# q and k reach the score layout by copies inside SBUF, the first tiles are reordered, and GpSimd waits behind two-operand work

## The chip, the cores and the metric

One Trainium2 chip, 8 cores. Each core computes two of the 16 images, with the same program and nothing exchanged. The metric is the device time of the slowest core in microseconds. Before the change it is 388.72 us, the median of 2 runs (388.38 to 389.06).

## The reference

The input is x, 16 images of 96 channels and 32x32 pixels. Two blocks follow each other, each a residual around a group norm (32 groups of 3 channels, no weights):

```
x = x + mamba_block(group_norm(x))       # L0
x = x + attention_block(group_norm(x))   # L1
```

L0 runs a 3x3 convolution (96 to 32 channels, the same weights) on the image, on the image mirrored in columns and on the image mirrored in rows: three branches. Each is normalised over its 32 channels and goes as a sequence of 1024 positions through a Mamba layer with 64 inner channels and 16 states:

```
xm, z = in_proj(u);  xc = silu(causal_conv4(xm));  dt = softplus(...)
h[t] = exp(dt[t] * A) * h[t-1] + dt[t] * xc[t] * B[t]      # 64 x 16 states
y[t] = sum_s h[t] * C[t] + xc[t] * D;   out = out_proj(y * silu(z))
```

The three outputs are joined to 96 channels, normalised and projected. L1 is neighbourhood attention in three branches of two heads of 16 channels, with windows 3, 5 and 7 and dilations 1, 2 and 3; each branch adds a relative position bias, takes the softmax over its window, weighs v, and a final projection joins the branches. All is float32.

## The kernel before, in words

The program writes the order of each engine's work out by hand: `schedule()` (line 144) fills one list per engine (`WORK`), and every engine runs through its own list, waiting on semaphores for what it needs. `put` appends; `at(slot, ..., lag)` puts work beside tile or pair number `slot` (TensorE at `slot`, the others `lag` slots later); `finish` empties a slot. Queues are in order, SP's too, which issues all the DMAs in the body.

**Startup.** TensorE runs 12 matmuls on zeros (`WARM`, lines 902 to 904), then turns the convolution's weights (`center_taps`, line 917, whose result VectorE copies in `turn_taps`), then convolves image 0 (line 955). Image 1's convolution is spread behind the first tiles. A convolution half ends in a square with bias on ScalarE (L1186 is the helper line of all ScalarE work), the same with bias and no square on VectorE (`conv_dve`, line 1482), a variance matmul (line 966), a root on ScalarE and a product (`xhat`, line 1487). `flip` writes the branch's sequence to xseq; a DMA `xn4` (line 829) copies it four times with a shift, for the matmuls `in_x` and `in_z` (line 998). `join_weights` scales and joins small weights.

**Tiles.** A branch of an image is a unit, 6 per core. A unit has 8 tiles of 8 inner channels x 16 states = 128 partitions and 1024 positions, 48 tiles in all. Per tile TensorE spreads dt and dt*x to the 128 rows in PSUM (`decay` line 1052, `input` line 1032; line 898 for the first three tiles), ScalarE takes the exponential, VectorE multiplies the input by B (line 1545) and runs the scan (line 1552), GpSimd multiplies the state by C (line 1685), and TensorE sums over the states (`sum`, line 1070; the first sum waits for the bank of image 1's convolution). The next unit's softplus (lines 1509 to 1523) and the splitting of dt and dt*x in three bf16 parts (`hi`, `rest`, `mid`, `lo`) run between the tiles. The silu of z (`silu_z`) needs another table of ScalarE and comes with two table loads; the first three units' silu come together. The front banks of PSUM are used in turn, so that a matmul waits until the reader of the one before it in that bank is done.

**Between the blocks.** `first_result` (line 720) adds L0's result to xin, `astats`, `agmean`, `agvar` make the second group norm, and `order` writes the normalised image in the order of each branch's windows; `order2` (line 740) is branch 2's part, 9 pieces in three groups. `qk` (line 1107) makes q and k, 96 rows each in the order branch, head, channel.

**Handoff.** q and k are split in three bf16 parts (`ahi`, `arest`, `amid`, `alo`). The scores want, for each of 6 groups (branch and head), 6 slots of 16 channels stacked on 96 partitions, with the parts of q and k so paired that one bf16 matmul sums the six products. So each part is stored to DRAM by SP (line 872) and, after a wait for that store, loaded into its slots (line 883), one DMA of 192 KB per slot: 16 partitions x 6 groups x 2 KB. The slots of each part stand in `RUNS`.

**Attention.** 25 pairs per image (a pair is a block of queries for two heads). For each: scores (line 1132), bias and maximum on VectorE (1598), exponential and sum on ScalarE, reciprocal on VectorE (1605), product on GpSimd (1712), transposes (1150), copies out, and the product with v (1173), which lag some pairs. Image 1's order, q, k, parts and v run between image 0's pairs.

## Time and profile before

| | |
|---|---|
| median of 2 runs | 388.72 us |
| profiled execution | 390.66 us, its span 388.9 us |
| cores of that execution | 379.9 to 388.9 us; the page is core 0's, the slowest |
| mean granted TensorE clock | 0.82 to 0.87 of full |
| TensorE / VectorE / ScalarE / GpSimd busy | 300.9 / 293.5 / 210.1 / 190.9 us |
| chain that ended last | TensorE 37%, VectorE 28%, issue 16%, DMA 10%, ScalarE 4% |
| DMAs | 27.58 MB; loads of the parts land after 5.7 us (median), shift copies (xn) after 6.6 us |

The page cuts the span in 40 slices of 9.7 us and gives each engine's busy share as a digit. A busy TensorE is not one at its peak. An idle stretch of an engine is put down to what released it. Idle time of an engine costs only where the chain runs through it. PE is TensorE, PEld its weight loads, DVE VectorE, ACT ScalarE, POOL GpSimd, SPq SP's DMA issues.

### The profile page before, as it was taken

The numbers are of one execution on the slowest core, as the hardware profiler recorded it, in microseconds if no ns is written. First come the engines' busy times: TensorE is split into PE (matmuls) and PEld (weight loads), VectorE is DVE, ScalarE is ACT, GpSimd is POOL, SyncE is SP. The second block draws the span as 40 slices with busy tenths as digits, with TensorE's granted clock in tenths as the row PEclk, the third lists the DMA queues.
The fourth block names the chain that finished last, engine by engine and source line by source line (L and its number), as shares of the span: only waits on it lengthen the run. The fifth ranks groups of instructions, "written<-read, shape, count | busy, mean of one in ns | idle before, by whom it ended". The sixth has DMA issues, their size and how long they took to land.

```text
span 388.9 us, 4824 instructions; the slowest of 8 cores (379.9 to 388.9 us)
## 1 busy us (share of the span) xinstructions
PE 300.9 (77%) x1520; PEld 119.8 (31%) x1520; DVE 293.5 (75%) x540; ACT 210.1 (54%) x445; POOL 190.9 (49%) x161
## 2 busy tenths in 40 slices
PE   8799997976667788678776972778845798778884
PEld 3433332321101111111111310111435457665562
DVE  4323248986899999999999899998533758756884
ACT  1113566449776834665654551525613878856691
POOL 1200012596369869748756674656511465433460
PEclk9699999997969867767888695558995589967999
DMA  7768640732065224402500620000792008900101
GB/s 190 159 42 79 84 86 21 190 117 63 0 89 158 65 32 122 103 2 62 141 0 14 140 51 0 1 0 20 143 177 25 2 24 165 174 11 1 42 3 40
DMA packets 17595, 27.58 MB, mean 71 GB/s; under 512 B 3198, under 2 KB 10576, under 8 KB 17570
## 3 DMA queue, kind: packets, MB, share of 16 engines
q1 hardware_dynamic: 17426, 26.88, 34.8%
q10 hardware_dynamic: 144, 0.39, 0.4%
q8 instruction: 12, 0.20, 0.2%
q14 instruction: 13, 0.11, 0.1%
HBM read 16.64 MB, written 5.93 MB: 58 GB/s over the span
## 4 chain that ended last, share of the span: by engine, by line
PE 37%; DVE 28%; issue 16%; DMA 10%; ACT 4%; SPq 2%; POOL 1%; DVEq 0%; ACTq 0%
DVE hs L1552 9%; PE psum L955 7%; DMA parts_scratch<-parts 6%; DVE hs L1545 6%; PE psum L1070 3%; PE psum L1150 3%; PE psum L1032 2%; DMA qk_st<-parts_scratch 2%; PE psum L1107 2%; PE psum L1052 2%; PE psum L1173 2%; PE psum L904 2%; PE psum L978 2%; DVE stack L1598 2%; PE psum L1132 2%
## 5 line engine op out<-in xcount | busy, mean ns | idle before, releaser
L1685 POOL TENSOR_TENSOR hs<-hs,arena 128x1024 f32<-128x1024 f32 x47 | 111.4, 2370 | 68.4 <-DVE hs L1552 36.1
L1552 DVE TENSOR_TENSOR_SCAN hs<-psum,hs 128x1024 f32<-128x1024 f32 x48 | 109.2, 2277 | 0.0
L1186 ACT ACTIVATE psum<-psum,a_col 128x1024 f32<-128x1024 f32 x48 | 52.0, 1083 | 73.7 <-PE psum L1052 67.1
L1545 DVE TENSOR_TENSOR hs<-psum,arena 128x1024 f32<-128x1024 f32 x48 | 58.2, 1212 | 14.4 <-PE psum L1032 9.4
L1712 POOL TENSOR_TENSOR stack<-stack,rden 128x384 f32<-128x384 f32 (+4 forms) x50 | 35.2, 707 | 53.3 <-DVE rden L1605 53.3
L1186 ACT ACTIVATE stack<-stack,mx 128x192 f32<-128x192 f32 (+4 forms) x100 | 41.2, 414 | 20.9 <-DVE mx L1598 20.8
L1052 PE MATMUL psum<-stack,pick_dt 96*128 96x512 bf16 x90 | 34.5, 473 | 22.1 <-DVE hs L1552 22.0
L1032 PE MATMUL psum<-stack,pick_dt 96*128 96x512 bf16 x90 | 35.1, 480 | 17.1 <-DVE hs L1545 15.3
L1598 DVE CUSTOM_DVE_ANT_0 stack<-psum,bias 128x192 f32<-128x192 f32 (+4 forms) x100 | 27.2, 307 | 17.7 <-PE psum L1132 17.4
L1070 PE MATMUL psum<-hs,consts 128*32 128x512 f32 x192 | 36.0, 813 | 2.6 <-DVE early L1482 2.0
L955 PE MATMUL psum<-early 96*96 96x512 f32 x72 | 35.9, 638 | 2.0 <-DVE early L1470 2.0
L1150 PE MATMUL psum<-consts,stack 128*96 128x128 f32 (+4 forms) x164 | 30.1, 305 | 2.0 <-POOL stack L1712 0.7
L712 DVE COPY xz<-psum 96x512 f32<-96x512 f32 (+1 forms) x32 | 21.8, 681 | 5.4 <-PE psum L1150 5.2
L1052 PEld LDWEIGHTS psum<-stack,pick_dt 96*128 96x128 bf16 x90 | 6.9, 107 | 59.9 <-DVE hs L1552 39.2
L1032 PEld LDWEIGHTS psum<-stack,pick_dt 96*128 96x128 bf16 x90 | 6.5, 105 | 57.9 <-DVE hs L1545 34.1
L763 POOL TENSOR_TENSOR hs<-hs,part 128x512 f32<-128x512 f32 x1 | 1.2, 1152 | 44.3 <-ACT part L1186 44.3
L1150 PEld LDWEIGHTS psum<-consts,stack 128*96 128x96 f32 (+4 forms) x164 | 20.0, 148 | 4.0 <-POOL stack L1712 2.1
L1186 ACT ACTIVATION_READ_ACCUMULATOR stack<-stack,mx 128x1 f32 (+3 forms) x100 | 18.8, 188 | 0.0
L955 PEld LDWEIGHTS psum<-early 96*96 96x96 f32 x72 | 11.8, 174 | 21.5 <-issue 19.0
L1116 PEld LDWEIGHTS psum<-wts,early 96*80 96x80 f32 (+4 forms) x164 | 16.7, 178 | 3.2 <-ACT arena L1186 1.4
L1116 PE MATMUL psum<-wts,early 96*80 96x32 f32 (+4 forms) x164 | 17.0, 257 | 0.9 <-ACT arena L1186 0.9
L1132 PE MATMUL psum<-qk_st 96*128 96x192 bf16 (+4 forms) x50 | 9.1, 277 | 10.6 <-DMA qk_st<-parts_scratch 9.1
(174 smaller groups left out, 498.6 us busy)
## 6 DMA issues: line engine op xcount, KB each, us to landing
arena<-bc_scratch SPq DMA_DIRECT2D x10, 512.0 KB
stack<-part SPq DMA_DIRECT2D x24, 192.0 KB, 3.9
parts_scratch<-parts SPq DMA_DIRECT2D x12, 192.0 KB, 5.2
qk_st<-parts_scratch SPq DMA_DIRECT2D x12, 192.0 KB, 5.7
hs<-parts_scratch SPq DMA_DIRECT2D x12, 192.0 KB, 5.9
xn<-xseq SPq DMA_DIRECT2D x4, 512.0 KB, 6.6
xin<-in_x SPq DMA_DIRECT2D x2, 384.0 KB, 7.6
out<-xin SPq DMA_DIRECT2D x4, 192.0 KB, 2.1
```

What stands on the lines that cost most here:

```text
L955: i = nc.tensor.matmul(conv_ps[I][h][0:C, :], conv_w[:, tap, :], xpad[:, I, y0 + h * H // 2:y0 + (h + 1) * H // 2, x0:x0 + W], start=tap = ...
L1032: i = nc.tensor.matmul(dx_ps[:, columns(h)], pick_dt[:, t // 2, :], stack[:, v, 1, 2 * h + t % 2, :], start=True, stop=True)
L1052: i = nc.tensor.matmul(dt_ps[T % 2][:, columns(h)], pick_dt[:, t // 2, :], stack[:, U % 2, 0, 2 * h + t % 2, :], start=True, stop=True)
L1070: i = nc.tensor.matmul(y_ps[o:o + CB, :], sum_states[:, m, :], hs[:, (U * TILES + 2 * m + g) % RING, columns(h)], start=m == 0, stop=m == ...
L1116: m = nc.tensor.matmul(front[0:nk, index * CB:(index + 1) * CB], positions(xg[:, br, :], br, i, c), v_w[:, br, :], start=True, stop=True)
L1150: m = nc.tensor.transpose(pt_ps[0:nk, bank(I, p), o:o + nq], sc[0:nq, ring(I, p), h, at:at + nk], ident[0:nq, 0:nq])
L1186: return nc.scalar.activation(out, in_, func, **k)
L1545: tt(hs[:, T % RING, :], dx_ps, bc[:, v, 0, :], ALU.mult).then_inc(u_done, 1)
L1552: nc.vector.tensor_tensor_scan(state, dt_ps[T % 2], state, 0.0, ALU.mult, ALU.add).then_inc(scan_done, 1)
L1598: nc.vector.tensor_tensor_reduce(sc[0:nq, r, h, 0:nk], s_ps[0:nq, bank(I, p), h * SEG:h * SEG + nk], bias(br, i, h), -1.0, 3e38, ALU.add, ...
L1685: tt(state, state, bc[:, v, 1, :], ALU.mult).then_inc(hc_done, 1)
L1712: tt(e, e, rden[0:nq, r, :].rearrange("p (h o) -> p h o", o=1).to_broadcast([nq, HEADS, nk]), ALU.mult).then_inc(norm_done, 1)
```

## The change

- **Handoff.** The stores to DRAM and the loads from it are gone. Each part goes straight from `parts` to its slots, one copy per slot and branch: 32 source rows of 2 KB to 16 partitions x 2 heads. For the rows to fall right, the columns of the q and k weights are permuted so that the head is innermost: six copies and one back on GpSimd at startup (`select`). The q and k bias comes permuted by three small DMAs. Waits on `part_stored` become waits on `qk_loaded`, 72 DMAs in all.
- **First tiles.** On TensorE dt(0) goes ahead of in_z(1), two taps of image 1's convolution go behind the first input. `rest(0,1)` and `scan(0,0)` follow tile 0 directly. in_z(3), var(1,1), xhat(1,1), the residuals, image 1's flips and the shift copies go two to four tiles down. silu_z is spread over four units. For image 1 the bias after the convolution runs on ScalarE, not VectorE.
- **GpSimd.** Its products of tiles 39 and 40 wait for x1 and for the second group norm's variance. Branch 2's order moves from VectorE to GpSimd for image 1, and its last third for image 0 to ScalarE.
- **Startup.** The 12 warming matmuls and their memset are gone.

```diff
-QK_LOADS = 2 * SLOTS
+QK_LOADS = 2 * SLOTS * NBR
-WARM = 6
...
-    put(("in_x01", 0), conv(1, 0, 0, 1), ("in_x", 0), ("in_x", 1), ("in_z", 0), ("in_z", 1), conv(1, 0, 1, 3), ("dt", 0), ("dt", 1), ("bc", 0, 0),
-        ("bc", 0, 1), ("bc", 1), ("bc", 0, 2), ("bc", 0, 3), conv(1, 0, 3, 6), ("decay", 0, 0), ("input", 0, 0), on=("pe",))
+    put(("in_x01", 0), conv(1, 0, 0, 1), ("in_x", 0), ("in_x", 1), ("in_z", 0), ("dt", 0), ("in_z", 1), ("dt", 1), ("bc", 0, 0),
+        ("bc", 0, 1), ("bc", 1), conv(1, 0, 1, 4), ("bc", 0, 2), ("bc", 0, 3), ("decay", 0, 0), ("input", 0, 0), conv(1, 0, 4, 6), on=("pe",))
...
-            at(first + 3 + (n == 3), ("in_z", n))
+            at(first + 3 + 3 * (n == 3), ("in_z", n))
-            at(first + 6, ("silu_table",), *(("silu_z", U) for U in (range(3) if n == 2 else (n,))), lag=0)
+            at(first + 6, ("silu_table",), *(("silu_z", U) for U in ((0,), (1, 2), (3, 4), (5,))[n - 2]), lag=0)
...
-            at(max(first - 6, 9), ("xn4", n), lag=0)
+            at(max(first - 6, 11), ("xn4", n), lag=0)
...
-    at(6, ("var", 1, 1))
-    at(8, ("xhat", 1, 1), lag=0)
+    at(8, ("var", 1, 1))
+    at(10, ("xhat", 1, 1), lag=0)
...
-    at(6, ("residual", 0), lag=0)
-    at(8, ("residual", 1), lag=0)
+    at(8, ("residual", 0), lag=0)
+    at(12, ("residual", 1), lag=0)
...
-        at(9 + br, ("flip", 1, br, None), lag=0)
+        at(11 + br, ("flip", 1, br, None), lag=0)
...
-        if T:
+        if T == 0:
+            put(("rest", 0, 1), ("scan", 0, 0))
+        elif T > 1:
             put(("scan", *divmod(T - 1, TILES)))
...
+    out[39], out[40] = ("x1", 0), ("gv", 0)
...
             if item[0] == "order":
-                return item[1] == 0 and item[3] < 2
+                return item[3] < 2 or item[1] > 0
...
-                    sp.dma_start(parts_dram[f, m], parts[:, f, m, :]).then_inc(part_stored[f][m], 16)
                 elif name == "qk_load":
                     I, f, m = item[1:]
-                    sp.wait_ge(part_stored[f][m], 16 * (I + 1))
+                    sp.wait_ge((a_hi_done, a_mid_done, a_lo_done)[m][f], I + 1)
...
-                        sp.dma_start(qk_st[I][slot * HD:(slot + 1) * HD, f, :, :],
-                                     parts_dram[f, m].rearrange("(g d) t -> d g t", d=HD)).then_inc(qk_loaded, 16)
+                        for br in range(NBR):
+                            sp.dma_start(qk_st[I][slot * HD:(slot + 1) * HD, f, br * HEADS:(br + 1) * HEADS, :],
+                                         parts[rows_of(br), f, m, :]).then_inc(qk_loaded, 16)
...
-            pe.wait_ge(warm, 1)
-            for n in range(WARM):
-                nc.tensor.matmul(fronts[1][0:C, :], ys[:, 0:C], ys[:, 0:HALF], start=True, stop=True)
...
+                    if I:
+                        A(hc[:, I, columns(h)], conv_ps[I][h][0:C, :], ACT.Identity, bias=conv_b[:, :]).then_inc(conv_copied, 1)
...
+                    pool.wait_ge(select_done, 1)
+                    for f in range(2):
+                        for b in range(NBR):
+                            src = qk_w[:, f, rows_of(b)].rearrange("p (h d) -> p d h", h=HEADS)
+                            m = nc.gpsimd.tensor_copy(qk_turned[:, f, rows_of(b)].rearrange("p (d h) -> p d h", h=HEADS), src)
+                    m.then_inc(select_done, 1)
+                    pool.wait_ge(select_done, 2)
+                    nc.gpsimd.tensor_copy(qk_w, qk_turned).then_inc(select_done, 1)
...
+                        if part_name == "x1":
+                            pool.wait_ge(x1_ready, 2)
+                        elif part_name == "gv":
+                            pool.wait_ge(a_gv_done, 1)
```

## Rows read from the trace of the kernel before

**Rows 1.** The page, 40 slices: busy tenths of VectorE.

```profile
DVE  4323248986899999999999899998533758756884
```

**Rows 2.** The chain in order of time: start us, us, what.

```profile
273.49 5.41 DMA parts_scratch<-parts
...
286.75 8.72 DMA qk_st<-parts_scratch
...
338.77 3.38 DMA hs<-parts_scratch
```

**Rows 3.** Waits: who for whom, us in total, times, longest.

```profile
PE psum L1132 <- DMA qk_st<-parts_scratch: 9.1, 1, 9.1
...
PE psum L1132 <- DMA hs<-parts_scratch: 3.6, 1, 3.6
```

**Rows 4.** Timeline of SP: start, us, engine, line, what.

```profile
269.78 0.35 SPq L872 DMA_DIRECT2D parts_scratch<-parts  x1
...
317.01 5.82 SPq L872 DMA_DIRECT2D parts_scratch<-parts  x3
```

**Rows 5.** Lines 883 and 849: ns of one issue, least/median/most.

```profile
L883 SPq DMA_DIRECT2D qk_st<-parts_scratch x12: 303/428/714, 271.8 to 286.7; - x12
L849 SPq DMA_DIRECT2D stack<-part x24: 600/634/1605, 65.9 to 221.6; - x24
```

**Rows 6.** Stretches: busy by engine, then PEclk, DMA share, GB/s.

```profile
190.00:191.00 1.00, 0.81 (x6) 0.29 (x10) 1.00 (x2) 0.98 (x2) 0.79 (x1) 0.91 1.07 284
290.00:292.00 2.00, 0.00 (x0) 0.00 (x0) 0.00 (x0) 0.00 (x0) 0.00 (x0) 0.50 1.08 130
```

**Rows 7.** Timeline of VectorE, lines 1401 and 720.

```profile
22.24 0.15 DVE L1401 TENSOR_TENSOR small<-small 96x1 f32<-96x1 f32 x1
232.66 2.36 DVE L720 TENSOR_TENSOR xin<-ys,xin 96x512 f32<-96x512 f32 x1
240.21 2.19 DVE L1401 TENSOR_TENSOR small<-small 96x1 f32<-96x1 f32 x1
284.98 1.00 DVE L720 TENSOR_TENSOR xin<-ys,xin 96x512 f32<-96x512 f32 x1
```

**Rows 8.** Timeline of VectorE, line 740, of image 0 and 1.

```profile
253.61 3.68 DVE L740 TENSOR_SCALAR early<-xin,small 96x110 f32<-96x110 f32 x3
301.39 1.10 DVE L740 TENSOR_SCALAR early<-xin,small 96x121 f32<-96x121 f32 x3
```

**Rows 9.** Groups by form: busy us, mean ns of one, idle before.

```profile
L740 POOL TENSOR_SCALAR early<-xin,small 96x121 f32<-96x121 f32 x4 | 1.9, 486 | 0.0
```

**Rows 10.** Timeline ahead of tiles 0 and 1.

```profile
54.22 2.82 PE L955 MATMUL psum<-early 96*96 96x512 f32 x6
61.52 1.23 DVE L1545 TENSOR_TENSOR hs<-psum,arena 128x1024 f32<-128x1024 f32 x1 [0.63 <-PE psum L898]
```

**Rows 11.** Timeline: tile 6, the variance matmul, tile 8.

```profile
87.25 1.23 DVE L1545 TENSOR_TENSOR hs<-psum,arena 128x1024 f32<-128x1024 f32 x1 [1.34 <-PE psum L1070]
92.39 2.02 PE L966 MATMUL psum<-sq,consts 96*96 96x512 f32 x2 [3.25 <-ACT xz L1186]
98.20 1.23 DVE L1545 TENSOR_TENSOR hs<-psum,arena 128x1024 f32<-128x1024 f32 x1 [4.21 <-PE psum L1032]
```

**Rows 12.** Startup: two timeline rows, then a stretch as in rows 6.

```profile
1.45 7.88 PE L904 MATMUL psum<-ys 96*96 96x512 f32 x12 [1.45 <-DVE ys L1384]
9.35 3.42 PE L917 MATMUL psum<-consts,hs 32*96 32x32 f32 x18
18.00:20.00 2.00, 2.00 (x3) 0.57 (x3) 0.00 (x0) 0.00 (x0) 0.00 (x0) 0.50 0.64 149
```

**Rows 13.** Page, groups: GpSimd's first part work and the idle before.

```profile
L763 POOL TENSOR_TENSOR hs<-hs,part 128x512 f32<-128x512 f32 x1 | 1.2, 1152 | 44.3 <-ACT part L1186 44.3
```

**Rows 14.** Stretches of line 1712: GpSimd busy and count, PEclk, DMA.

```profile
305.00:310.00 5.00, 2.56 (x3) 0.50 0.00 0
335.00:340.00 5.00, 2.65 (x4) 1.00 0.87 153
```

More of the change, by code:

```diff
@@ L189, in schedule @@
     put(("select",), ("rest", 0, 0), ("lo", 0, 0), on=("pool",))
-    at(0, ("bc", 0, 3), ("mid", 0, 0), ("rest", 0, 1), ("mid", 0, 1), ("sp_exp", 1), ("sp_log", 1), ("lo", 0, 1), ("stack", 0), lag=0)
+    at(0, ("bc", 0, 3), ("mid", 0, 0), ("mid", 0, 1), ("sp_exp", 1), ("sp_log", 1), ("lo", 0, 1), ("stack", 0), lag=0)
     for n in range(1, UNITS):
@@ L533, in program @@
         conv_ready = sem("conv_ready")
-        warm = sem("warm")
         select_done = sem("select_done")
@@ L557, in program @@
         conv_dve = sem("conv_dve")
+        conv_copied = sem("conv_copied")
         rstd_done = sem("rstd_done")
@@ L603, in program @@
         a_lo_done = [sem(f"{x}_lo_done") for x in "qk"]
-        part_stored = [[sem(f"{x}_{m}_stored") for m in PARTS] for x in "qk"]
         qk_loaded = sem("qk_loaded")
@@ L636, in program @@
         select = raw_tile(128, DIRECT, 128)
+        qk_turned = raw_tile(C, 2, C)
+        qkv_b = raw_tile(C, 2)
         bc_w0 = raw_tile(128, 2 * 128).rearrange("p (n o s) -> p n o s", n=2, o=D8)
@@ L739, in order2 @@
                 at = sum(CLASS2[n][2] for n in range(c))
-                m = ops.tensor_scalar(xg[:, 2, at:at + a * b].rearrange("p (h w) -> p h w", h=a), v, sm(I, 19), sm(I, 20), ALU.mult, ALU.add)
+                dst = xg[:, 2, at:at + a * b].rearrange("p (h w) -> p h w", h=a)
+                if ops:
+                    m = ops.tensor_scalar(dst, v, sm(I, 19), sm(I, 20), ALU.mult, ALU.add)
+                else:
+                    m = nc.scalar.activation(dst, v, ACT.Identity, scale=sm(I, 19), bias=sm(I, 20))
             m.then_inc(xg_done2, len(classes))
@@ L781, in _ @@
                     sp.dma_start(dst[rows_of(U)], io["weights"][WEIGHT_AT[name]].rearrange("(c t) o -> c t o", t=TAPS)).then_inc(rest_loaded, 16)
+            for b in range(NBR):
+                sp.dma_start(qkv_b[rows_of(b)], io["weights"][WEIGHT_AT["qkv_b"]][rows_of(b), 0:2].rearrange("(h d) f -> d h f", h=HEADS)).then_inc(rest_loaded, 16)
             for U in range(2):
@@ L923, in _ @@
                 elif name == "join_weights":
-                    pe.wait_ge(rest_loaded, 16 * 8)
+                    pe.wait_ge(rest_loaded, 16 * 11)
                     for h in range(2):
@@ L1063, in _ @@
                     if T == 1:
-                        pe.wait_ge(conv_act, 2 * B)
-                        pe.wait_ge(conv_dve, 2 * B)
+                        pe.wait_ge(conv_copied, 2)
                     for g in range(2):
@@ L1104, in _ @@
                     pe.wait_ge(xg_done, 2 * (I + 1))
+                    pe.wait_ge(select_done, 3)
                     pe.wait_ge(xg_done2, len(CLASS2) * (I + 1))
@@ L1322, in _ @@
                     A(s, s, ACT.Exp, scale=-0.5).then_inc(rstd2_done, 1)
+                elif name == "order" and item[2] == 2 and not by_pool(item):
+                    order2(act, None, *item[1::2])
                 elif name == "order" and item[2] in (0, 1):
@@ L1430, in join_weights @@
             def join_weights():
-                dve.wait_ge(rest_loaded, 16 * 8)
+                dve.wait_ge(rest_loaded, 16 * 11)
                 nc.vector.tensor_copy(pick_dt[:, :, :].rearrange("p k c -> p (k c)"), rest[:, 0:TAPS * 128])
@@ L1435, in join_weights @@
                 tt(in_x0, in_x0, taps0, ALU.mult)
-                nc.vector.tensor_scalar(q_b[:, 0:1], w["qkv_b"][:, 0:1], HD ** -0.5, None, ALU.mult)
-                nc.vector.tensor_copy(q_b[:, 1:2], w["qkv_b"][:, 1:2])
+                nc.vector.tensor_scalar(q_b[:, 0:1], qkv_b[:, 0:1], HD ** -0.5, None, ALU.mult)
+                nc.vector.tensor_copy(q_b[:, 1:2], qkv_b[:, 1:2])
                 nc.vector.tensor_scalar(d_diag[:, :], ident, w["d_par"], None, ALU.mult)
@@ L1477, in _ @@
                     join_weights()
-                elif name == "conv" and item[4] == CONV_TAPS:
+                elif name == "conv" and item[1] == 0 and item[4] == CONV_TAPS:
                     I, h = item[1:3]
@@ L1485, in _ @@
                     dve.wait_ge(rstd_done, 2 * I + h + 1)
-                    dve.wait_ge(conv_dve, 2 * I + h + 1)
+                    if I:
+                        dve.wait_ge(conv_copied, h + 1)
+                    else:
+                        dve.wait_ge(conv_dve, h + 1)
                     tt(hc[:, I, columns(h)], hc[:, I, columns(h)], sq[:, columns(h)], ALU.mult).then_inc(xh_done, 1)
@@ L1582, in _ @@
                     statistics(I, xin[:, I, :], 12, a_bst_done, a_mv_done)
-                elif name == "order" and item[2] == 2 and not by_pool(item):
-                    order2(dve, nc.vector, *item[1::2])
                 elif name in ("arest", "alo") and item[2]:
@@ L1645, in _ @@
                     m.then_inc(select_done, 1)
+                    pool.wait_ge(select_done, 1)
+                    for f in range(2):
+                        for b in range(NBR):
+                            src = qk_w[:, f, rows_of(b)].rearrange("p (h d) -> p d h", h=HEADS)
[3 more added lines that the diff above has]
+                    nc.gpsimd.tensor_copy(qk_w, qk_turned).then_inc(select_done, 1)
                 elif name == "rest" and by_pool(item):
```

17 lines of the change are left out of this document (5 added, 12 removed).

## The prediction, as put on record before the result

> **What bounds the kernel now.** I read the page's 40 slices first. VectorE is 80 to 90% busy and more from about 58 to 233 us [rows 1]: there the kernel runs two VectorE passes per tile, 48 tiles long, and whatever leaves VectorE's queue or fills a hole in it shortens the kernel. Then I read the chain that ended last. After the tiles it is made of DMAs: the parts of k go out to DRAM in 5.41 us and the rest in as much again, the last load takes 8.72 us, and the first score matmul starts behind it at 295.5; the same happens for the second image, ending 338.77 + 3.38 = 342.15 [rows 2]. The list of waits says how much of that is standstill: TensorE waits 9.1 us for the first set (from 286.4) and 3.6 us for the second [rows 3]. The other seven cores show the same two waits, so this is the structure of the program and not one core's bad luck. The timeline then gives the small stalls priced below.
>
> **Handoff of q and k.** Removed: 12 stores (192 KB each) and the wait for them to land. Replaced: 24 loads of 192 KB become 72 copies of 64 KB, 36 for each image, same bytes, same destinations of 16 partitions. What can set the end is the issue on SP's queue or the data rate.
> Issue: a 96-row load took 0.43 us of SP (median), the nearest other SBUF to SBUF copy, with more and smaller pieces, 0.63 [rows 5]. A new copy has 32 pieces of 2 KB, so 0.43 is the nearer row: 36 x 0.43 = 15.5 us.
> Rate: with nothing but loads to 16 partitions in flight the DMA engines are saturated (share 1.08) at 130 GB/s; the copies that fill 96 partitions ran at 284 GB/s [rows 6]. The slow ones have another source too (DRAM, not SBUF), but I put the difference to the narrow destination, the cautious reading, and the new copies keep that: 65.5 KB / 130 = 0.50 us each. That is above the issue price, so I take 0.50 per copy, 0.43 and 0.63 as ends. The total is 36 x 0.50 = 18.0 us.
> A rule of the Trainium skill speaks against the change: "SBUF — State Buffer", section "Door 1: The DMA port swizzle", says a DMA's bandwidth follows the number of ports that its partitions reach, and that 16 partitions reach 4 of 16 and get 104 to 109 GB/s. An estimate by it is 0.60 to 0.63 us a copy. The trace agrees in kind, and its number is 130.
> First image: copies can start where the first store did, 269.8 [rows 4]. k's first part is ready at 273.5 [rows 2], before the nine copies of q's first part are through (4.5 us), so nothing starves. End 269.8 + 18.0 + 1 to land = 288.8, say 289.5 with the odd gap, against 295.5: **-6.0** (0.43: -8, no more, as TensorE has other work until 286.4 and VectorE a little longer; 0.63: -2.0).
> Second image: start 317.0 [rows 4], k's first part about 7 us later, end at 317.0 + 18.0 + 1 = 336, before TensorE asks for it at 338.6. The whole wait goes: **-3.6** (0.63: end 340.7, -1.5). Nothing is queued behind these copies on SP but the stores of the output.
>
> **GpSimd behind two-operand work.** Where a GpSimd product runs, VectorE instructions that read two SBUF operands stretch: the sum into xin took 2.36 us at 232.66 and 1.00 at 284.98; a 96x1 product took 2.19 us at 240.21 and 0.16 at 22.24 [rows 7]. The two new waits hold GpSimd's products of tiles 39 and 40 until these are over. Saving 1.36 + 2.03 = **-3.4**. GpSimd is held up for some 2 us twice. Behind it wait only the state sums of TensorE, which lag five tiles, and GpSimd, 49% busy, waits for VectorE ahead of nearly every product, so it catches up. Cost 0; without that slack it would be 2 us.
>
> **order on branch 2.** The first image's third group leaves VectorE (3.68 us at 253.61 [rows 8]) for ScalarE, where three pieces of some 0.5 us go ahead of the decay of tile 44. So the next tile moves 3.6 us up, but its scan waits for the later decay: I give it **-2.3** (-3.6 to -1). In the second image nine pieces in three groups of 1.10 to 1.31 us leave VectorE [rows 8] for GpSimd, where one takes 0.49 us [rows 9]: 9 x 0.49 = 4.4 us over three pairs of 2 us, beside one product of at most 0.8 us per pair. It fits. VectorE gets back 3.5 us, but ScalarE and TensorE at half clock are as late: **-1.5** (0 to -3.5).
>
> **New order of the first tiles.** Four terms.
> (a) TensorE computes dt(0) before in_z(1), and two conv taps (2 of the 3 in 2.82 us [rows 10]) go behind the first input. TensorE's queue was the last to arrive at tile 0, so up to 1.9 us, less 0.7 of waiting on ScalarE's read of in_x: **-1.2** (-0.5 to -1.9).
> (b) scan(0,0) fills the hole of 0.63 us ahead of tile 1 [rows 10]: **-0.6**.
> (c) The bias of the second image's conv goes to ScalarE, straight behind its square (0.67 us each). VectorE loses 2 x 0.74 us; for the second one the state sum starts earlier too, and the 1.34 us that tile 6 waited [rows 11] shrinks: **-0.7** and **-1.2**.
> (d) At 92.39 the variance matmul sat on TensorE's queue waiting for ScalarE (two table loads, three silu and one in_x between), and decay 7 and input 8 sat behind it; VectorE idled 4.21 us at 98.20 [rows 11]. The variance goes two tiles down, two of the three silu go to a later unit. The next to ask ScalarE is dt(2), one tile on, when in_x is long read. Late next is decay 7 on ScalarE, behind the table load, at about 93.7, under VectorE's tile 8. **-4.0**.
> Against it: flips and the shift copy of branch 0 of the second image go two tiles down while in_x(3) stays at tile 13. A shift copy takes 6.6 us to land (median of the page), the slack is 7 to 8 us: **+0.7** (0 to 1.5).
>
> **Startup.** The 12 warming matmuls (7.88 us) go. They end at 9.3 us, and 18 small tap matmuls follow in 3.42 us at full clock; the first convolutions run at half clock (0.50) all the same [rows 12]. So the warming buys only the taps. Without it these run at 1.2 GHz instead of 2.4: up to +3.4, started 0.3 earlier; both bounds are -0.3 and +3.1. I take **+2.5**, since VectorE's turning of the taps waits for all 18. The seven GpSimd copies that permute the weights cost nothing: GpSimd stands idle for 44.3 us after its own constants [rows 13]. If they were late they would hold up qk at 258 only. Three small DMAs more on SP (3 x 0.43) delay loads with over 10 us in hand: 0.
>
> **Sum.** -6.0 - 3.6 - 3.4 - 2.3 - 1.5 - 1.2 - 0.6 - 1.9 - 4.0 + 0.7 + 2.5 = **-21.3**. The profiled execution took 390.7 us (span 388.9), so 369.4 for its like; it lies 1.9 above the median of the runs, 388.7, which makes **367.5 us**.
>
> **Rivals.**
> *The narrow copies are slower than the loads (0.63 us each).* For it: the narrowest destination, and a source of 32 rows too. Against it: 130 GB/s with the same destinations. The handoffs give -2.0 and -1.5 instead of -9.6: 373.6 us. By the port rule of the Trainium skill's page "SBUF — State Buffer" it would be this case. Chance 0.17.
> *The tiles give it back.* The stall at 98.20 goes to another place in TensorE's queue (the shift copy for in_x(3), or dt(2)). VectorE's idle then stays 4 us and more: 372 us. For it: TensorE's queue is in order and everything shifted is dense. Against it: VectorE has no other hole over 2 us. Chance 0.12.
> *TensorE keeps its clock.* In the first pairs the granted clock was 0.50 after the 9 us standstill and pairs went at 3 in 5 us; at 1.00 they went at 4 in 5 us [rows 14]. If the shorter gap leaves the clock up, 9 pairs save 0.5 us each: 363 us. Against it: after the taps and a gap of only 2 us the clock was 0.50 as well [rows 12]. Chance 0.15.
> *Slower.* If both ends of a copy, 32 source rows and 16 destination rows, take their time one after the other, a copy costs twice the load's share, 1.0 us, and 36 of them 36 us. The handoffs then end 11.3 and 11.8 us later than now instead of 9.6 earlier: 400 us. It decides from 0.84 us a copy (72 copies against 48.9 us of room and the other 11.7 us). For it: no row shows this form. Against it: the other SBUF to SBUF copies are the fastest DMAs of the trace. Chance 0.03.
> *The ordering of GpSimd does nothing*, because some other GpSimd instruction meets the same two: +3.4, 371 us. Chance 0.03.
>
> **From the cases to the numbers.** The forecast has 0.50, at 367.5, and its own range is 363 to 372 from the ends of the terms. The range 361 to 376 takes in all rivals but the slower one and the outer parts of two more, some 0.2 in all. Two per cent, about what a measurement of this kernel can tell from no change, is 381 and 396.5: faster 0.94, within 0.03 (copies at 0.75 us or so), slower 0.03.
>
> **What would show it.** 36 copies in about 18 us with TensorE's wait for qk_st under 4 us and none for hs; the product at tile 40 at 0.16 us; no idle over 2 us ahead of tile 8; the taps at 6 to 7 us instead of 3.4; clock of the first pairs still 0.50. Wrong would be: copies over 0.6 us each, or a VectorE idle of 4 us elsewhere in the tiles.

## The result: 392.6 us, no faster than before

The changed kernel takes 392.61 us (median of 23 executions, 389.48 to 396.17), the kernel before, on the same chips, 389.09 (22 executions). The ratio is 1.0085, with a 95% interval of 1.006 to 1.011. So it is some 3 us slower, and outside the forecast's range of 361 to 376. The profiled execution took 393.9 us, its span is 392.1 on core 0 (382.4 to 392.1 over the cores). Rows below are of core 0 unless another is named, in both kernels, so that like is laid beside like. Medians are over all executions; ratios and their intervals leave out the executions in which some cores ran slower at a lower granted clock.

**The page** of the changed kernel, 40 slices: VectorE's busy tenths, the granted clock, the DMA engines' busy share.

```profile
DVE  4323158497998059999999999997831546848884
PEclk9999999999685569796886799666995579969999
DMA  7569650474008501540160044000332003320101
```

In [rows 1] VectorE reads 8 and 9 in nearly every slice of the tiles. Here there are a dip to 4 in the eighth slice (69 to 78 us) and a hole, 8-0-5, in slices 13 to 15 (118 to 147 us). Where it begins the DMA row reads 8 and 5. The list of waits says how much VectorE stood ahead of the tile product (us in total, times, longest):

```profile
DVE hs L1551 <- PE psum L1032: 22.6, 5, 11.0
```

Before, that wait was 9.4 us in all and 4.2 at most, the 4.21 of [rows 11]. It is gone as forecast, and one of 11.0 has come.

**Where the time went**, by the start of the products of each tile (after minus before, core 0):

| stretch | change, us | what |
|---|---|---|
| start to tile 0 | -0.3 | warming gone, dt(0) earlier |
| tile 0 to 2 | -1.1 | scan(0,0) in the hole, conv bias |
| tile 2 to 3 | **+4.5** | stall A |
| tile 3 to 7 | +0.6 | |
| tile 7 to 8 | -4.3 | the variance stall |
| tile 8 to 14 | +0.1 | |
| tile 14 to 16 | **+15.3** | stall B |
| tile 16 to 37 | -1.4 | |
| tile 37 to 47 | -7.7 | GpSimd's two waits, order on ScalarE |
| tile 47 to the first score | +0.1 | handoff of image 0 |
| first score to the second image's | +1.1 | handoff of image 1 |
| from there to the end | -3.7 | |

They add up to +3.2, the difference of the spans. The last row is the pairs of the second image. There the clock was 0.50 from 355 to 360 us before, and after the change 1.00 from 355 us on; no step of the change aims there, and over the eight cores this stretch took 42.8 to 46.9 us before and 42.9 to 46.2 after.

Core 0 is the slowest core, and four entries are larger or smaller there than elsewhere. From the start to tile 0 the median of the cores gained 2.2 us, not 0.3. From tile 14 to 16 the cores took 15.5 to 21.9 us, against 6.6 to 7.8 before: core 0 lost the most (15.3), the median core about 10. From tile 45 to 47 three cores lost 1.1 to 1.5 us and the other five gained 0.4 to 1.1. The two handoff rows are +0.5 and +0.3 by the medians of the cores. The entries of stall A (+4.5 to +5.3), of the variance (-4.3) and of tiles 39 to 42 (-3.2 to -4.3) are alike on all eight.

**Stall A, tile 3.** Timeline (start, us, engine, line, what, idle ahead and what ended it):

```profile
67.12 2.35 POOL L1702 TENSOR_TENSOR hs<-hs,arena 128x1024 f32<-128x1024 f32 x1 [2.24 <-DVE arena L1524]
69.43 1.15 POOL L778 TENSOR_TENSOR part<-hs,part 128x512 bf16<-128x512 f32 x1
70.61 2.67 SPq L860 DMA_DIRECT2D stack<-part  x4
...
75.74 0.59 PE L1032 MATMUL psum<-stack,pick_dt 96*128 96x512 bf16 x2 [3.14 <-DMA stack<-part]
76.37 1.23 DVE L1551 TENSOR_TENSOR hs<-psum,arena 128x1024 f32<-128x1024 f32 x1 [5.16 <-PE psum L1032]
```

`("scan", 0, 0)` moved up in the list of every engine, GpSimd's too. There it is the product of tile 0 (L1702), which starts only at 67.12, behind VectorE's scan, and runs 2.35 us, and lo(0,1) (L778) now stands behind it. lo(0,1) is the last input of the stack copy. Before, both lo's ran back to back and the copy was issued at 65.87; now it is 70.61, and tile 3 stands 5.16 us.

**Stall B, tiles 15 and 16.** The same view:

```profile
110.05 0.59 SPq L864 DMA_DIRECT2D bc_scratch<-bc_raw  x1
115.39 1.28 SPq L872 DMA_DIRECT2D arena<-bc_scratch  x2
116.71 5.48 SPq L840 DMA_DIRECT2D xn<-xseq  x2
123.03 8.47 SPq L860 DMA_DIRECT2D stack<-part  x4
...
131.82 1.98 PE L998 MATMUL psum<-xn,in_xw 128*64 128x512 f32 x4 [9.54 <-DMA xn<-xseq]
...
137.36 1.22 DVE L1551 TENSOR_TENSOR hs<-psum,arena 128x1024 f32<-128x1024 f32 x1 [11.03 <-PE psum L1032]
138.98 1.97 PE L998 MATMUL psum<-xn,wts 128*64 128x512 f32 x4 [1.66 <-ACT xz L1186]
144.84 1.22 DVE L1551 TENSOR_TENSOR hs<-psum,arena 128x1024 f32<-128x1024 f32 x1 [4.06 <-PE psum L1032]
```

Two orders meet. On SP's queue the shift copy of in_x(3) (L840, 0.5 MB) is now behind bc_load(2) (L872, twice 0.5 MB), which itself waits on SP for bc_store to land. Before, it left at 106.94, ahead of both. So it is issued ten microseconds later, behind 1 MB, and the second shift copy and the stack copy (0.75 MB) follow at once. The stretches (busy and count by engine, then clock, DMA share, GB/s) show the DMA engines at 162 to 165 GB/s all through; 2.75 MB are due in one go:

```profile
118.00:122.00 4.00, 3.59 (x12) 0.46 (x12) 4.00 (x4) 3.29 (x4) 4.00 (x4) 0.50 0.90 165
122.00:126.00 4.00, 0.28 (x1) 0.00 (x0) 4.00 (x4) 1.94 (x2) 3.93 (x4) 0.50 0.96 162
126.00:130.00 4.00, 0.00 (x0) 0.00 (x0) 0.33 (x1) 0.00 (x0) 2.68 (x2) 0.50 0.83 162
```

In_x(3) sits in TensorE's queue ahead of decay 15, so all engines stand. The 6.6 us for a shift copy to land, on which the forecast built, is a median over the four copies of the kernel before (6.3 to 7.1); in this stretch the median of the two is 13.4.

**The handoff.** The issues of line 887 (ns least/median/most), with the time to landing of both images' copies:

```profile
L887 SPq DMA_DIRECT2D qk_st<-parts x36: 589/592/2132, 275.2 to 299.0; - x36
...
DMA to landing us min/median/max: 2.2/2.2/3.8
```

A stretch of it, and the timeline of SP and of the first matmul on each image's set:

```profile
276.00:282.00 6.00, 4.37 (x30) 1.06 (x28) 4.45 (x6) 3.86 (x4) 4.83 (x3) 1.00 0.40 98
```

```profile
275.22 24.36 SPq L887 DMA_DIRECT2D qk_st<-parts  x36
...
301.26 0.77 PE L1132 MATMUL psum<-qk_st 96*128 96x192 bf16 x4 [9.21 <-DMA qk_st<-parts]
...
349.06 0.50 PE L1132 MATMUL psum<-hs 96*128 96x192 bf16 x2 [4.68 <-DMA hs<-parts]
```

36 copies take 24.36 us of SP, 0.68 us each, and 26.0 pass from the first issue to the first score; before it was 25.7 (269.78 to 295.52). A copy lands 2.2 us after its issue, at the median as at the least, and the DMA engines are 0.40 busy: in general nothing queues behind the issue. TensorE's waits are 9.2 and 4.7 us, against 9.1 and 3.6 in [rows 3].

### The profile page after: what moved, and what is told of

Same layout as the page of the kernel before. It is cut to its first block, busy times and chain, and to the rows that moved or that the text cites. A ratio compares the mean times of both kernels' runs of the same rounds, so it can differ in the third digit from the quotient of the medians.

```text
span 392.1 us, 4852 instructions; the slowest of 8 cores (382.4 to 392.1 us)
## 1 busy us (share of the span) xinstructions
PE 288.8 (74%) x1508; PEld 113.8 (29%) x1508; DVE 280.3 (71%) x525; ACT 212.4 (54%) x450; POOL 195.2 (50%) x177
## 4 chain that ended last, share of the span: by engine, by line
PE 32%; DVE 22%; issue 14%; SPq 12%; DMA 10%; ACT 5%; POOL 2%; ACTq 0%; DVEq 0%; POOLq 0%
SPq L887 11%; DVE hs L1558 9%; PE psum L955 8%; DVE hs L1551 5%; DMA xn<-xseq 4%; PE psum L1052 3%; DMA stack<-part 2%; PE psum L1069 2%; PE psum L1150 2%; PE psum L978 2%; PE psum L1173 2%; PE psum L1032 2%; DMA xin<-in_x 2%; DVE stack L1602 2%; PE psum L1107 2%
## 5 line engine op out<-in xcount | busy, mean ns | idle before, releaser
L1702 POOL TENSOR_TENSOR hs<-hs,arena 128x1024 f32<-128x1024 f32 x47 | 111.3, 2368 | 74.7 <-DVE hs L1558 33.3
L1052 PE MATMUL psum<-stack,pick_dt 96*128 96x512 bf16 x90 | 33.9, 466 | 25.7 <-DVE hs L1558 25.7
L1032 PE MATMUL psum<-stack,pick_dt 96*128 96x512 bf16 x90 | 33.8, 465 | 14.9 <-DVE hs L1551 10.5
L955 PE MATMUL psum<-early 96*96 96x512 f32 x72 | 38.2, 673 | 1.9 <-DVE early L1473 1.9
L1069 PE MATMUL psum<-hs,consts 128*32 128x512 f32 x192 | 34.8, 787 | 1.8 <-ACT early L1186 1.0
L1150 PE MATMUL psum<-consts,stack 128*96 128x128 f32 (+4 forms) x164 | 29.1, 297 | 2.2 <-POOL stack L1729 0.7
L772 POOL TENSOR_TENSOR hs<-hs,part 128x512 f32<-128x512 f32 x1 | 1.2, 1155 | 42.9 <-ACT part L1186 42.9
L1186 ACT ACTIVATE part<-arena 128x512 bf16<-128x512 f32 x20 | 12.1, 623 | 8.9 <-DVE arena L1529 3.9
```

The lines of the kernel that those rows point to most:

```text
L955: i = nc.tensor.matmul(conv_ps[I][h][0:C, :], conv_w[:, tap, :], xpad[:, I, y0 + h * H // 2:y0 + (h + 1) * H // 2, x0:x0 + W], start=tap = ...
L1032: i = nc.tensor.matmul(dx_ps[:, columns(h)], pick_dt[:, t // 2, :], stack[:, v, 1, 2 * h + t % 2, :], start=True, stop=True)
L1052: i = nc.tensor.matmul(dt_ps[T % 2][:, columns(h)], pick_dt[:, t // 2, :], stack[:, U % 2, 0, 2 * h + t % 2, :], start=True, stop=True)
L1069: i = nc.tensor.matmul(y_ps[o:o + CB, :], sum_states[:, m, :], hs[:, (U * TILES + 2 * m + g) % RING, columns(h)], start=m == 0, stop=m == ...
L1150: m = nc.tensor.transpose(pt_ps[0:nk, bank(I, p), o:o + nq], sc[0:nq, ring(I, p), h, at:at + nk], ident[0:nq, 0:nq])
L1186: return nc.scalar.activation(out, in_, func, **k)
```

## Experiments

All are compared with the kernel before on the same chip; "385 (0.99)" is the median with the ratio to it.

**Flips and shift copies put back.**

```diff
-            at(max(first - 6, 11), ("xn4", n), lag=0)
+            at(max(first - 6, 9), ("xn4", n), lag=0)
-        at(11 + br, ("flip", 1, br, None), lag=0)
+        at(9 + br, ("flip", 1, br, None), lag=0)
```

> The changed kernel with one thing undone: the flips of the second image's branches and the shift copies of in_x go back from tiles 11 to 13 to tiles 9 to 11, so that the shift copy for in_x(3) is on the DMA queue ahead of bc_load(2) and its 1 MB again. Theory (the forecast's step 'flips and shift copy, +0.7' was the one that failed): the standstill ahead of tiles 15 and 16, 15.3 us on core 0, goes whole: 392.6 - 15.3 = 377 us (374 to 380), VectorE's idle ahead of tile 15 under 1 us. Rival 1, the copy is late for another reason (VectorE's xhat(1,1), two tiles later too, feeds the flip): idle stays 5 us and more, 385 us or over. Rival 2, the tiles get the time back but the pairs lose it: idle gone, total over 384.

Measured: 389.05 us, 1.0002 (0.997 to 1.003). Tile 15 came in time (3.3 us after tile 14), but tile 16 stood, and the total fell by 3.5 us where 15 were expected. Neither the theory's number nor rival 1 fits. Part of the miss is the 15.3 itself, which was core 0's: from tile 14 to 16 the cores now took 11.6 to 12.9 us, some 5 less than in the changed kernel by the medians. What was left at tile 16 is taken up below.

**lo(0,1) ahead of GpSimd's product of tile 0.**

```diff
         if T == 0:
-            put(("rest", 0, 1), ("scan", 0, 0))
+            put(("rest", 0, 1), ("scan", 0, 0), on=("sp", "pe", "act", "dve"))
+            put(("rest", 0, 1), on=("pool",))
+        elif T == 1:
+            put(("scan", 0, 0), on=("pool",))
```

> The changed kernel with one thing undone: on GpSimd alone the product of tile 0 stands behind lo(0,1) again, as before; VectorE keeps scan(0,0) ahead of tile 1. Theory: lo(0,1) on GpSimd waited behind the product, the product for the scan, and so the stack copy of unit 0 was issued 4.7 us later, and tile 3 stood 5.2 us: undone, tile 3 moves 4.5 us up and the total is 392.6 - 4.5 = 388 us (386.5 to 389.5). Rival: TensorE meets the next wait there (the copy lands late anyway), or what follows (tiles 15, 16) absorbs it: 391 to 393.

Measured: 388.08 us, 0.9971 (0.994 to 1.000): -4.5 against the changed kernel, as expected. In the timeline the stack copy leaves at 65.68 and tile 3's idle is down from 5.16 to 1.47:

```profile
65.68 2.67 SPq L863 DMA_DIRECT2D stack<-part  x4
...
72.38 1.22 DVE L1554 TENSOR_TENSOR hs<-psum,arena 128x1024 f32<-128x1024 f32 x1 [1.47 <-PE psum L1035]
```

**Both.**

> Both undone at once, the rest of the change kept. Theory: the two standstills are independent, 15.3 + 4.5 = 19.8 us: 373 us (370 to 376); what is left of the forecast of 367.5 is the handoff of q and k, whose 9.6 us did not come. Rival: they are the same slack seen twice (the later one is set by bc_load, whose wait follows the tiles): no better than the flips alone, 376 to 378.

Measured: 383.12 us, 0.9841 (0.977 to 0.991). The gains do not replace each other (388.08 and 389.05 alone), so the rival's reason falls, but it is 10 us short of the theory. Its timeline, core 0:

```profile
105.05 1.24 ACT L1189 ACTIVATE xseq<-early,wts 32x1024 f32<-32x1024 f32 x1 [5.22 <-DVE early L1496]
...
107.79 0.60 SPq L867 DMA_DIRECT2D bc_scratch<-bc_raw  x1
...
115.26 1.28 SPq L875 DMA_DIRECT2D arena<-bc_scratch  x2
118.17 2.70 SPq L863 DMA_DIRECT2D stack<-part  x4
...
123.97 1.08 PE L1001 MATMUL psum<-xn,wts 128*64 128x512 f32 x4 [2.92 <-ACT xz L1189]
...
128.97 0.83 PE L1035 MATMUL psum<-stack,pick_dt 96*128 96x512 bf16 x2 [2.39 <-DMA stack<-part]
...
129.89 1.22 DVE L1554 TENSOR_TENSOR hs<-psum,arena 128x1024 f32<-128x1024 f32 x1 [5.11 <-PE psum L1035]
```

Tile 8 started 6.5 us earlier than before (91.69 against 98.20), but bc_load(2) left at 115.26, only 0.6 earlier (115.87). The first row says why: the flip stands 5.22 us on ScalarE for xhat(1,1) (VectorE, tile 10 since the variance moved), and the copy of bc(2) that bc_store needs is queued behind the flip. The stack copy then runs behind bc_load's 1 MB. And in_z(3), which the change put behind in_x(3), waits 2.92 us for ScalarE.

**SP's order alone:** the shift copy of in_x(3) ahead of bc_load(2), flips left where the change put them.

```diff
-        if n > 2:
+        if n > 3:
             at(max(first - 6, 11), ("xn4", n), lag=0)
...
+        if n == 2:
+            at(11, ("xn4", 3), lag=0)
         at(first + TILES + 3 if n > 1 else 1, ("bc_load", n), lag=0)
```

> The changed kernel with nothing but SP's order altered: the shift copy of in_x(3) is issued ahead of bc_load(2) (1 MB); flips stay at tiles 11 to 13. Theory A (it is the place behind the 1 MB that made the shift copy take 13.4 us to land): the copy is issued at 113.4 instead of 116.7 and lands in 7 us, tile 15 stands about 1 us instead of 11, the stack copy of unit 2 becomes the last to arrive at tile 16; the total falls by 4 to 8 us from 392.6. Theory B (the flips' lateness as such): 391 to 393. The run with the flips put back gained only 3.5 us where 15.3 was expected, because tile 16 then waited for the stack copy: the same is expected here.

Measured: 384.70 us, 0.9900 (0.984 to 0.996). -7.9, the upper end: theory A. One line of order on one queue gives back most of stall B, and more than the flips put back did: tiles 14 to 16 take 9.1 to 10.5 us over the cores, where the changed kernel took 15.5 to 21.9 and the kernel before 6.6 to 7.8. By the medians of the cores that is 7.8 us, as much as the total gained.

**0.5 MB out of the way** (to the kernel with both orders put back).

```diff
-            at(max(first - 6, 9), ("xn4", n), lag=0)
+            at({3: 9, 4: 15, 5: 18}[n], ("xn4", n), lag=0)
```

> The kernel with both orders put back (383.1 us), and the shift copy for in_x(4), which is not needed before tile 21, moved from tile 10 to tile 15, behind the stack copy of unit 2. Theory: what stands tile 16 still 6.4 us is the DMA engines' own load (bc_store, 0.5 MB shift copies twice, 1 MB bc_load, 0.75 MB stack copy, all due by tile 16): 0.5 MB less in that stretch is 3 to 4.5 us, total 379 to 380. Rival: the stack copy is slow by itself (its form) or waits for a part: total 382.5 to 384 and the idle ahead of tile 16 stays 5 to 6 us.

Measured: 383.57 us, 0.9869 (0.981 to 0.993), no gain. TensorE at tile 16, in the timeline:

```profile
130.26 1.01 PE L1035 MATMUL psum<-stack,pick_dt 96*128 96x512 bf16 x2 [3.40 <-DMA stack<-part]
```

The theory falls: 0.5 MB less in the stretch gains nothing. bc_load is issued at 115.70 here, 2.6 us ahead of the stack copy as in the run above; that it sets the arrival is likely by this order, and the next run bears on it.

**Nothing behind the flip:** lo(0,1) ahead, and SP's order as above, flips at 11 to 13.

> The changed kernel with GpSimd's lo(0,1) back ahead of its product of tile 0, and the shift copy of in_x(3) issued ahead of bc_load(2), flips left at tiles 11 to 13. Theory: with the flips put back to tile 9 ScalarE's flip stood 5.2 us waiting for xhat(1,1) (VectorE, tile 10), and the copy of bc(2) and with it bc_store and bc_load behind it; with the flips at 11 bc_load(2) is not held by that, the idle ahead of tile 16 shrinks from 6.3 to 2 to 4 us: 379 to 381, better than the 383.1 of both orders put back. Rival: the DMA engines' load alone sets tile 16 (1 MB, then 0.75 MB): 383 to 384.5.

Measured: 377.40 us, 0.9721 (0.967 to 0.977), 5.7 less than with both orders put back (4.7 by the ratios). The only difference is that the flips and shift copies stand one to two tiles lower, the copy of in_x(3) ahead of bc_load(2) in both. In the timeline bc_load(2) leaves 4.1 us earlier and tile 16 stands 2.71 instead of 5.11:

```profile
111.18 3.01 SPq L877 DMA_DIRECT2D arena<-bc_scratch  x2
...
128.04 1.23 DVE L1556 TENSOR_TENSOR hs<-psum,arena 128x1024 f32<-128x1024 f32 x1 [2.71 <-PE psum L1037]
```

**in_z(3) back at tile 12** (to the kernel with both orders put back).

```diff
-            at(first + 3 + 3 * (n == 3), ("in_z", n))
+            at(first + 3 + (n == 3), ("in_z", n))
```

> The kernel with both orders put back (flips at tiles 9 to 11, lo(0,1) ahead; 383.1 us), and in_z(3) back from tile 14 to tile 12, ahead of in_x(3) on TensorE's queue. Theory: behind in_x(3) its matmuls wait 2.9 us for ScalarE's read of in_x, which stands behind a table load and the silu of units 1 and 2; with in_z(3) ahead that wait goes, and only the stack copy's is left at tile 16, up to 2.9 us less: 380 to 382.5. Rival: the stack copy lands at the same time all the same and takes over the wait: 382.5 to 384.

Measured: 382.83 us, the median of 380.03, 380.75, 382.83, 383.49 and 399.63; the ratio is 0.9787 (0.970 to 0.988). The wait for ScalarE is gone, and the one for the stack copy has grown from 2.39 to 5.14; tile 16 stands 4.59 instead of 5.11. Timeline:

```profile
127.80 1.01 PE L1035 MATMUL psum<-stack,pick_dt 96*128 96x512 bf16 x2 [5.14 <-DMA stack<-part]
```

In the trace this is the rival: two waits in parallel, of which taking one away gives half a microsecond at tile 16. The totals do not decide: the ratio is 2.1 us below that of both orders put back (0.9841), as the theory has it, but the intervals overlap.

The same was written for the fastest version below, with in_z(3) at tile 13 ahead of in_x(3). It gave no time, as the engines deadlock in that order, each waiting for another.

**The handoff alone**, on the kernel before: everything else of the change left out.

> The kernel before with the handoff of q and k alone changed: permuted weight columns, 36 copies SBUF to SBUF per image instead of stores and loads. Theory: a copy costs 0.68 us of the issuing queue, 36 take 24.4 us, as long as stores and loads did (25.7 us from the first issue to the first score), so no gain: 388.7, -1 to +1.5. Rival (the forecast): 0.50 us a copy and -9.6 us: 379. Rival 2: the copies do gain, and the gain was eaten in the changed kernel by its neighbours (VectorE's and ScalarE's later work): 384 or less here.

Measured: 389.30 us, 1.0014 (0.997 to 1.006). No gain, so the forecast's -9.6 falls, and rival 2 too. The timeline of the two first score matmuls:

```profile
294.89 0.77 PE L1128 MATMUL psum<-qk_st 96*128 96x192 bf16 x4 [8.71 <-DMA qk_st<-parts]
...
342.34 0.50 PE L1128 MATMUL psum<-hs 96*128 96x192 bf16 x2 [4.48 <-DMA hs<-parts]
```

**Two queues for the copies** (to the kernel with both orders put back): ScalarE issues 12 of the first image's 36.

```diff
+                elif name == "qk_act":
+                    f, m = item[1:]
...
+                    for slot in (first + n for first, count in RUNS[f][m] for n in range(count)):
+                        for br in range(NBR):
+                            act.dma_start(qk_st[0][slot * HD:(slot + 1) * HD, f, br * HEADS:(br + 1) * HEADS, :],
+                                          parts[rows_of(br), f, m, :]).then_inc(qk_loaded, 16)
```

> The kernel with both orders put back (383.1 us); of the 36 copies of the first image's handoff 12 are issued by ScalarE instead of SP (q's second part after its conversions, the third parts of q and k after the projection). Theory, the copies are bound by their issue (0.68 us each on one queue with the DMA engines 0.4 busy): SP's 24 end 16.3 us after the first, ScalarE's by 20 us, and TensorE's wait for them falls from 9.2 to 3 to 4 us: total 377 to 379. Rival, they are bound by the 16 partitions they are written to: the data of 36 copies take as long from two queues, the wait stays 8 to 9 us, 382.5 to 384.

Measured: 379.07 us, 0.9751 (0.968 to 0.982), 4 less. Same bytes, same destinations, yet in the stretch where both queues issue the engines carry 154 GB/s instead of 98, and the wait is 1.85 us instead of 8.86. ScalarE's issues, the stretch, and the first score in the timeline:

```profile
L1358 ACTq DMA_DIRECT2D qk_st<-parts x12: 567/615/795, 267.0 to 278.7; - x12
```

```profile
266.00:272.00 6.00, 5.12 (x33) 2.45 (x33) 3.93 (x4) 2.74 (x4) 3.34 (x4) 1.00 0.63 154
```

```profile
281.04 0.77 PE L1135 MATMUL psum<-qk_st 96*128 96x192 bf16 x4 [1.85 <-DMA qk_st<-parts]
```

So the first image's handoff is bound by its issue. The 154 GB/s alone would not rule out that a narrow destination sets the pace, as the two queues wrote to different groups of 16 partitions at a time (the slots in `RUNS`). It does so together with the landings of the changed kernel, where a copy is in place 2.2 us after its issue, at the median as at the least. That agrees with a rule of the Trainium skill, "DMA: Bandwidth & Descriptors", section "Rules for kernel authors": spreading DMAs over several issuing engines gives no bandwidth, it saves only the sequencer's issue time. Here it was the issue time that counted.

**GpSimd's two waits alone**, on the kernel before.

> The kernel before with the two new waits of GpSimd alone (products of tiles 39 and 40 behind VectorE's two-operand sum and product). Theory, as forecast: -3.4 us, 385.3 (384.5 to 386.5), the 96x1 product at tile 40 at 0.16 us instead of 2.19. Rival: GpSimd's delay costs what is gained: 388 to 389.5.

Measured: 385.25 us, 0.9906 (0.987 to 0.994): -3.0 by the medians, -3.7 by the ratio, as forecast. The two instructions that took 2.36 and 2.19 us in [rows 7], in VectorE's timeline:

```profile
231.90 0.69 DVE L722 TENSOR_TENSOR xin<-ys,xin 96x512 f32<-96x512 f32 x1
...
237.77 0.15 DVE L1403 TENSOR_TENSOR small<-small 96x1 f32<-96x1 f32 x1
```

**No warming**, on the kernel before.

> The kernel before without its 12 warming matmuls, nothing else. Forecast: the 18 tap matmuls run at half clock, +2.5 us (391.2). Theory now, from the changed kernel's trace (taps 3.44 us, granted clock 1.00 from the first matmul on, and 1.00 at 12 to 20 us too where it was 0.50 to 0.72 with the warming): 0, between -1 and +0.5 (387.5 to 389).

Measured: 387.37 us, 0.9961 (0.993 to 0.999): -1.5, no loss. What the theory says of the clock is answered in the section on the hardware. In TensorE's timeline the taps take what they took in [rows 12], and start 1.5 us earlier on core 0 (0.9 by the medians of the cores):

```profile
7.86 3.44 PE L912 MATMUL psum<-consts,hs 32*96 32x32 f32 x18
```

**All together:** lo(0,1) ahead, SP's order, the shift copy of in_x(4) at tile 17, two queues for image 0.

> The kernel of the run beside it (lo(0,1) ahead, shift copy of in_x(3) ahead of bc_load(2)) with the shift copy of in_x(4) at tile 17, behind the stack copy of unit 2, and 12 of the first image's 36 handoff copies issued by ScalarE. Theory: 1 to 2.5 us less in the tiles and 4 us less in the handoff (as measured with two queues): 374 to 376. Rival: the two do not add (VectorE or ScalarE becomes the bound between tiles and scores): 377 to 379.

Measured: 375.29 us (371.48 to 378.04 in four executions), 0.9621 (0.953 to 0.971): the theory's number, but not its sum. bc_load(2) leaves at 107.02, the stack copy is waited for 0.6 us in all on core 0, and yet the tiles gained only 0.5 us by it: from tile 0 to 47 they took 193.9 us by the median of the cores, without the later shift copy 194.4. What is left at tile 16 is TensorE's wait for ScalarE's read (timeline):

```profile
107.02 4.44 SPq L877 DMA_DIRECT2D arena<-bc_scratch  x2
...
121.09 1.47 PE L1003 MATMUL psum<-xn,wts 128*64 128x512 f32 x4 [3.17 <-ACT xz L1191]
```

So the gain is the handoff's, and there it came on half of the cores. From tile 47 to the first score cores 1, 2, 5 and 7 took 24.1 to 24.5 us, as with two queues above, and cores 0, 3, 4 and 6 took 28.2 to 29.2. On these four, and on no other, the granted clock was 0.50 from 270 to 275 us, ahead of the first score. That stretch on core 0 and on core 1:

```profile
270.00:275.00 5.00, 5.00 (x20) 3.29 (x20) 0.68 (x1) 1.89 (x3) 0.00 (x0) 0.50 0.37 92
270.00:275.00 5.00, 3.32 (x36) 2.67 (x35) 3.86 (x6) 0.77 (x2) 1.26 (x1) 0.95 0.48 119
```

Core 0 went through 20 matmuls in it, core 1 through 36. The time of the kernel is that of its slowest core, so the 4 us came only in part. Why the clock fell on these cores was not tried.

**Two queues for both images.** ScalarE also issues the six copies of the third parts of image 1.

> As the run beside it, and in the second image too ScalarE issues the last parts' 6 copies. Theory, issue-bound copies: TensorE's wait for the second set (4.8 us) falls to 1 us, ScalarE pays 6 x 0.6 = 3.6 us beside the pairs: 1 to 3 us less than that run. Rival: ScalarE, 80 to 90% busy in the pairs, is the bound there and the 3.6 us come back: no difference or 1 us more.

Measured: 374.60 us, 0.9606 (0.954 to 0.967). SP's 30 copies end at 317.0, and TensorE's wait for the second set, 3.2 to 5.0 us over the cores in the run beside it, is at most 0.6. From the first score to the second image's it took 45.1 us instead of 47.9 by the medians of the cores, which is the theory's 1 to 3 us. The total cannot be told from the run beside it: inconclusive. SP's timeline is below. This is the version with the lowest median, 14 us below the kernel before and 18 below the changed one.

```profile
296.27 20.74 SPq L892 DMA_DIRECT2D hs<-parts  x30
```

## Why the prediction was wrong

The forecast was 25 us too low. Three of its steps missed that much together: the cost of a copy in the handoff (some 10 us), the place of the shift copies and the move of scan(0,0) (15 us and more). Both things that it named as signs of being wrong came: 0.68 us a copy, and idles of VectorE of 5.2 and 11.0 us. By its own steps:

- **Handoff, -6.0 and -3.6: measured +0.1 and +1.1.** The failed step is the cost of a copy. It was taken as the larger of an issue price and a rate, with 0.43 us for the issue, from loads out of DRAM, and 0.63, from the other SBUF to SBUF copy of [rows 5], as the far end. Measured: 0.59 us of an issue and 0.68 from one to the next. The nearer row was the one with the same kind of source, and even that is below what counts, as the pause to the next issue is not in it. The rival "narrow copies" had nearly the right size for a wrong reason. By the rule of the Trainium skill cited there ("SBUF — State Buffer", "Door 1: The DMA port swizzle") the data of a 16-partition copy take 0.60 to 0.63 us by an estimate from its figure. That this set the pace no run shows: a copy lands in 2.2 us without queueing, and two queues moved 154 GB/s.
- **Flips and shift copies, +0.7 (0 to 1.5): measured +15.3 on core 0 with in_z(3), about +10 on the median core.** This step failed by the most. It compared a landing time with the slack in tiles. It did not list what the shift copy is moved past on SP: bc_load(2), which waits there for bc_store and then sends 1 MB. The order run, -7.9 us from that line alone, shows it. Nor did it cost in_z(3) behind in_x(3), a wait of 2.9 us for ScalarE, which lies in parallel to the stack copy.
- **scan(0,0), -0.6: the hole is filled, and +4.5 comes at tile 3.** The step priced the move on VectorE and left out GpSimd's product, which moves with it. The run with lo(0,1) ahead returns 4.5 us.
- **Variance, -4.0: measured -4.3.** The step held. But moving it put xhat(1,1) behind the first flip, so that with the flips back in their place ScalarE stood 5.2 us: the gain stays only if the flips go down too, ahead of bc_load on SP.
- **conv bias, -0.7 and -1.2: the second held once stall A was gone.** Together with scan(0,0) it is -1.1 up to tile 2. At tile 6 the idle grew from 1.34 to 2.60 in the changed kernel; with lo(0,1) ahead it is 1.01, and tiles 3 to 7 take 1.0 us less than before on every core.
- **dt(0), -1.2: held, -1.1.** The -0.3 at tile 0 hides it: on core 0 the first eight convolution matmuls took 7.1 us instead of 6.2 without the warming, so that the last block of image 0's convolution begins 0.85 later. From that block to tile 0 it is 35.6 us before and 34.5 after, and counted from one and the same matmul it is -1.1 on each of the eight cores. Before, then after, in the timeline:

```profile
23.50 6.23 PE L955 MATMUL psum<-early 96*96 96x512 f32 x14
59.07 1.22 DVE L1545 TENSOR_TENSOR hs<-psum,arena 128x1024 f32<-128x1024 f32 x1 [2.99 <-PE psum L898]
24.35 6.23 PE L955 MATMUL psum<-early 96*96 96x512 f32 x14
58.81 1.23 DVE L1551 TENSOR_TENSOR hs<-psum,arena 128x1024 f32<-128x1024 f32 x1 [2.33 <-PE psum L902]
```

- **GpSimd's waits, -3.4: held,** shown alone (-3.0 to -3.7). From tile 39 to 42 core 0 gained 3.6.
- **order, image 0, -2.3: -3.6 at tile 45 on every core, then +1.1 to +1.5 at tile 47 on three cores and -0.4 to -1.1 on five,** by the trace only. **Image 1, -1.5:** not seen. The nine pieces took 0.49 to 0.50 us each on GpSimd, as priced, but lay between its products of line 1729, and TensorE waited 3.1 us for the last group.
- **Warming, +2.5: wrong in sign.** The step that failed is that a tap takes twice as long at half clock. The 18 taps took 3.44 us without the warming against 3.42 with it, though TensorE seems to have been at half clock (see below). The kernel gained 1.5 us.

The rival "the tiles give it back" had the right mechanism, and even the right place (the shift copy for in_x(3)), but was priced at 4 us, the size of the stall removed, as if a new stall could only be as large as the old one.

Left open: how much of tile 16's remaining 2.7 to 3.4 us is ScalarE's read alone, as the version that should have told it deadlocks.

## What to carry to other kernels

When a step is moved, write down for every engine, SP and GpSimd first, what now stands ahead of it and what behind. Both big losses came from one name in a list that all engines share. Price a DMA that is issued many times by the distance between issues on its queue, and if that times their number is as long as the stretch it has to fit in, split the issue over two queues before anything else. A landing time is good only for the traffic it was measured in: list what is ahead of the copy on its queue. A stall read from the slowest core is that core's: look at the other seven before it goes into a sum.

## What the runs showed of the hardware

An SBUF to SBUF copy of 64 KB in 32 pieces cost 0.59 us on SP and 0.57 to 0.80 on ScalarE (0.62 at the median), and on SP the next came 0.68 us after it, with the DMA engines 0.40 busy.

At the start of the program the view of the clock must be read with care: it writes 1.00 wherever the trace has no record of the clock. With 12 matmuls ahead (the kernel before) the first record starts at 6.5 us at 1.00; the clock is 0.50 from 13.3 us and 1.00 again from 20.2. In the changed kernel the first record starts only at 21.9 us, and without warming on the kernel before at 20.3. So the 1.00 of the stretch of [rows 12] after the change is no measured clock:

```profile
18.00:20.00 2.00, 2.00 (x3) 0.57 (x2) 0.00 (x0) 0.00 (x0) 0.00 (x0) 1.00 0.92 253
```

What tells the clock there is the pace of the convolution's matmuls. These are the stretches of line 955 alone in the changed kernel (PE, PEld, then PEclk, DMA share, GB/s):

```profile
15.00:20.00 5.00, 5.00 (x6) 1.77 (x7) 1.00 0.83 195
24.50:29.50 5.00, 5.00 (x12) 1.86 (x12) 1.00 1.03 50
```

Six in 5 us is also what the kernel before did from 15 to 20 us with the clock on record at 0.50, so TensorE very likely ran at half clock (1.2 GHz) up to 21.9 us after the change. The Trainium skill, "TensorE: Matmul & The Clock Gate", section "What's actually happening", calls the half clock the default of an idle engine; the pace of this start agrees, six matmuls in 5 us against twelve later. The 18 small taps show no such difference: 3.42 us at 1.00 on record, 3.44 without a record. So the warming did raise the clock for the taps, which did not need it, and lost it again before the convolutions. Without it the first eight convolution matmuls took 7.0 us instead of 6.2, but the taps started 1.5 us earlier (core 0 of both).
